# A macaron transformer block: gate projected first, weights fetched under the feed-forward, first unit scored at once, post-mix by head

## What was changed

The ten loads of the projection move into the DMA queue of the first feed-forward, the gate's first, with a semaphore of their own. The tiles come in the order gates, queries, keys and values. ScalarE reads a gate tile out of PSUM with Sigmoid and the bias at once, and VectorE scales all gates before the first query tile; the gate stores come before the query stores. The scores of attention's first unit are written into one pair of PSUM banks and staged by one activation into a tile that no other unit uses at that time; TensorE waits for the pool's memset only behind the first mix. The columns of the post-mix matrix are ordered head by head, so that the value matmuls read four neighbouring numbers at a time instead of every sixteenth.

```diff
-        def ffn(b, phase):
+        def ffn(b, phase, fetch_next=None):
...
                     sp.dma_start(w_dn[:, :, :], w_dn_dram).then_inc(weights_in, 16)
+                    if fetch_next:
+                        fetch_next(sp)
...
+            def fetch(sp):
+                sp.dma_start(w["vkqg".index("g")][:, :], wg).then_inc(gate_weights_in, 16)
+                with nc.allow_non_contiguous_dma(reason="a kilobyte of per-channel constants"):
+                    sp.dma_start(bias[:, :], bg.rearrange("(a p) -> p a", p=P)).then_inc(gate_weights_in, 16)
+                    for k in range(2):
+                        sp.dma_start(hscale[k * DH:(k + 1) * DH, :], head_scale.rearrange(
+                            "(a k) -> k a", k=2)[k:k + 1, :].to_broadcast([DH, PAIRS])).then_inc(gate_weights_in, 16)
+                for kind, src in (("q", wq), ("k", wk), ("v", wv)):
+                    sp.dma_start(w["vkqg".index(kind)][:, :], src).then_inc(inputs_in, 16)
+                sp.dma_start(memk[:, :], mem_k).then_inc(inputs_in, 16)
+                sp.dma_start(memv[:, :], mem_v).then_inc(inputs_in, 16)
+                sp.dma_start(w_o[:, :, :], wo.rearrange("(a p) n -> p a n", p=P)).then_inc(inputs_in, 16)
...
-                tiles = ([(kind, c, m) for c, (_, m) in enumerate(chunks(J)) for kind in "kv"]
-                         + [(kind, c, P) for c in range(NT) for kind in "qg"])
+                tiles = ([("g", c, P) for c in range(PAIRS)] + [("q", c, P) for c in range(NT)]
+                         + [(kind, c, m) for c, (_, m) in enumerate(chunks(J)) for kind in "kv"])
...
+                    dve.wait_ge(gate_weights_in, 16 * 4)
+                    for p in range(PAIRS):
+                        dve.wait_ge(g_sig, p + 1)
+                        v.tensor_scalar(gates[:, p, :], gates[:, p, :], hscale[:, p:p + 1], None,
+                                        ALU.mult).then_inc(g_ready, 1)
...
-                            a.activation(gates[:, c, :], proj[:, n % 3, :], ACT.Identity,
-                                         bias=bias[:, c:c + 1]).then_inc(g_copied, 1)
+                            act.wait_ge(gate_weights_in, 16 * 4)
+                            a.activation(gates[:, c, :], proj[:, n % 3, :], ACT.Sigmoid,
+                                         bias=bias[:, c:c + 1]).then_inc(g_sig, 1)
...
-                    act.wait_ge(g_copied, PAIRS)
-                    for p in range(PAIRS):
-                        a.activation(gates[:, p, :], gates[:, p, :], ACT.Sigmoid).then_inc(g_sig, 1)
...
-                    pe.wait_ge(inputs_in, 16 * 10)
+                    pe.wait_ge(gate_weights_in, 16 * 4)
...
+                    def stage_all(n):
+                        act.wait_ge(qk_ready, 1)
+                        a.activation(stage_first.rearrange("p (a k) n -> p k a n", k=2),
+                                     qk_ps[:, :, 0:PAIRS * n].rearrange("p k (a n) -> p k a n", n=n),
+                                     ACT.Copy).then_inc(qk_staged, 1)
+                        staged[0] += 1
...
-                                steps = attnT[0:m, c, s0:s0 + G, :].rearrange("p q (i h) -> p (q i) h", h=H)
+                                steps = attnT[0:m, c, s0:s0 + G, :].rearrange("p q (b x) -> p (q b) x", b=2)
...
-                                                steps[..., h], start=(c == 0 and h < 2),
+                                                steps[..., HALF * h:HALF * h + HALF], start=(c == 0 and h < 2),
...
-                    pe.wait_ge(zeroed, 1)
-                    for p in range(PAIRS):
-                        scores(0, p)
+                    def scores_at_once(n):
+                        for p in range(PAIRS):
+                            for c in range(2):
+                                for k in range(2):
+                                    ins = te.matmul(qk_ps[64 * c:64 * c + 64, k, n * p:n * (p + 1)],
+                                                    qT[64 * k:64 * k + 64, p, :],
+                                                    kT[64 * k:64 * k + 64, p, n * c:n * (c + 1)], start=True, stop=True)
+                        ins.then_inc(qk_ready, 1)
+                        made[0] += 1
+
+                    scores_at_once(half[0])
                     for p in range(4):
                         scores(1, p)
                     mix(0)
+                    pe.wait_ge(zeroed, 1)
...
-                        o = H * (i % (G // 2))
-                        sp.dma_start(dst[H * i:H * (i + 1), o:o + H], src).then_inc(mixes_in, 16)
+
+                        k = i % (G // 2)
+                        at = slice(H * k, H * k + H) if dst is mix_pre else slice(k, H * (G // 2), G // 2)
+                        sp.dma_start(dst[H * i:H * (i + 1), at], src).then_inc(mixes_in, 16)
```

More of the change, by code:

```diff
@@ L382, in _, with project_inputs, project @@
                         down(t)
-        def project(b, kT, v_sb, qT, w_o):
-            with ExitStack() as f:
[L390 to L394, removed]
+        def project_inputs(f, w_o):
+            w = [sb(f, f"p_w{n}", [P, HD]) for n in "vkqg"]
+            memv = sb(f, "p_memv", [MEM, HD])
+            memk = sb(f, "p_memk", [MEM, HD])
+            bias = sb(f, "p_bias", [P, PAIRS])
+            hscale = sb(f, "p_hscale", [P, PAIRS])
+            gate_weights_in = sem("p_gate_weights_in")
+            inputs_in = sem("p_weights_in")
+            def fetch(sp):
[10 more added lines that the diff above has]
+                sp.dma_start(w_o[:, :, :], wo.rearrange("(a p) n -> p a n", p=P)).then_inc(inputs_in, 16)
+            return (w, memv, memk, bias, hscale, gate_weights_in, inputs_in), fetch
+        def project(b, kT, v_sb, qT, w_o, inputs):
+            with ExitStack() as f:
+                w, memv, memk, bias, hscale, gate_weights_in, inputs_in = inputs
                 stats = sb(f, "p_stats", [P, NT, 6])
@@ L409, in project @@
                 turned = ps(f, "p_turned", [P, 2 * BANK])
-                inputs_in = sem("p_weights_in")
                 dve_step = sem("p_dve_step")
@@ L428, in project @@
                 first_queries_in = sem("p_first_queries_in")
-                g_copied = sem("p_g_copied")
                 g_sig = sem("p_g_sig")
@@ L444, in _ @@
                 def _(sp):
[L445 to L454, removed]
+                    for p in range(PAIRS):
+                        sp.wait_ge(g_ready, p + 1)
+                        sp.dma_start(gate_dram[:, p, :], gates[:, p, :]).then_inc(g_stored, 16)
                     for c in range(NT):
-                        sp.wait_ge(turned_read, len(chunks(J)) + c + 1)
+                        sp.wait_ge(turned_read, c + 1)
                         for k in range(2):
@@ L462, in _ @@
                             sp.dma_start(qT[:, :, :], q_dram[0]).then_inc(first_queries_in, 16)
-                    for p in range(PAIRS):
-                        sp.wait_ge(g_ready, p + 1)
-                        sp.dma_start(gate_dram[:, p, :], gates[:, p, :]).then_inc(g_stored, 16)
+                    sp.wait_ge(inputs_in, 16 * 6)
                     sp.wait_ge(g_stored, 16 * PAIRS)
@@ L477, in _ @@
                                std_ready).then_inc(xn_ready, 1)
-                    dve.wait_ge(inputs_in, 16 * 10)
+                    dve.wait_ge(gate_weights_in, 16 * 4)
[3 more added lines that the diff above has]
+                                        ALU.mult).then_inc(g_ready, 1)
                     for k, n in enumerate(normed):
@@ L496, in _ @@
                                                op1=ALU.mult).then_inc(rows_ready, 1)
-                    for p in range(PAIRS):
-                        dve.wait_ge(g_sig, p + 1)
-                        v.tensor_scalar(gates[:, p, :], gates[:, p, :], hscale[:, p:p + 1], None,
-                                        ALU.mult).then_inc(g_ready, 1)
                 @block.scalar
@@ L528, in _ @@
                         elif kind == "g":
-                            act.wait_ge(inputs_in, 16 * 10)
-                            a.activation(gates[:, c, :], proj[:, n % 3, :], ACT.Identity,
-                                         bias=bias[:, c:c + 1]).then_inc(g_copied, 1)
+                            act.wait_ge(gate_weights_in, 16 * 4)
+                            a.activation(gates[:, c, :], proj[:, n % 3, :], ACT.Sigmoid,
+                                         bias=bias[:, c:c + 1]).then_inc(g_sig, 1)
                         else:
@@ L564, in slot_free @@
                         elif kind == "g":
-                            pe.wait_ge(g_copied, c + 1)
+                            pe.wait_ge(g_sig, c + 1)
                         else:
@@ L581, in _ @@
                             slot_free(n - 3)
+                        if n == PAIRS:
+                            pe.wait_ge(inputs_in, 16 * 6)
                         for s in range(2):
@@ L608, in attention, with width_of @@
             with ExitStack() as f:
```

(37 more changed lines are left out.)

## What the kernel has to compute

```python
# x: (2, 1024, 128)
x = x + 0.5 * ffn(layernorm(x))
x = x + attn(layernorm(x))
x = x + 0.5 * ffn(layernorm(x))

def attn(x):
    q, k, v = heads(x @ Wq), heads(x @ Wk), heads(x @ Wv)
    k, v = concat([mem_k, k]), concat([mem_v, v])        # 4 memory positions
    dots = einsum('bhid,bhjd->bhij', l2norm(q), l2norm(k)) * 10
    dots = einsum('hg,bgij->bhij', W_pre_th, dots)       # pre-mix of heads
    dots = causal_mask(dots)
    dots = where(dots < top_k(dots, 64)[..., -1:], -max, dots)
    a = einsum('hg,bgij->bhij', W_post_th, softmax(dots))  # post-mix of heads
    out = einsum('bhij,bhjd->bhid', a, v) * head_scale
    return (merge(out) * sigmoid(x @ Wg + bg)) @ Wo
```

## Baseline

| what | value |
| --- | --- |
| time, median of 3 runs | 1965.86 us (1964.41 to 1967.84) |
| the profiled execution | 1965.05 us, span 1963.4 us |
| TensorE matmul busy | 1372.0 us (70%) |
| VectorE busy | 1400.9 us (71%) |
| ScalarE busy | 1216.0 us (62%) |
| GpSimd busy | 807.4 us (41%) |
| DMA moved | 189.43 MB |

### One profiled run, no edit

How to read it: one execution, slowest core, us unless ns; L and a number is a source line. 1 busy time by engine, 2 the same in 40 slices (tenths; PEclk the granted TensorE clock), 3 DMA queues, 4 the chain that set the end, 5 groups by cost and what they waited for, 6 DMA issues and landing times. The chain is left out here.

```text
span 1963.4 us, 59506 instructions
## 1 busy us (share of the span) xinstructions
PE 1372.0 (70%) x21817; PEld 913.6 (47%) x21817; DVE 1400.9 (71%) x4593; ACT 1216.0 (62%) x2769; POOL 807.4 (41%) x2223
## 2 busy tenths in 40 slices
PE   2489146677888888877443982567778888888765
PEld 1334134455555555557322441345555555556553
DVE  5736146778889998993856451567788899999847
ACT  1137345677889988873111472456778899898721
POOL 0000046666666665551000000566666766555400
PEclk9779556678889999877666795567779999988877
DMA  1102433455556666610011034334455666664100
GB/s 45 55 0 70 139 64 79 97 116 131 140 146 168 164 166 147 141 40 11 9 35 55 0 98 119 65 87 97 114 136 144 152 159 172 166 151 111 40 18 11
DMA packets 245593, 189.43 MB, mean 96 GB/s; under 512 B 117777, under 2 KB 241361, under 8 KB 245217
## 3 DMA queue, kind: packets, MB, share of 16 engines
q1 hardware_dynamic: 245216, 184.91, 38.4%
HBM read 94.62 MB, written 90.21 MB: 94 GB/s over the span
## 5 line engine op out<-in xcount | busy, mean ns | idle before, releaser
L870 POOL TENSOR_SCALAR a_first<-a_z_tab,a_sigma,a_mv 128x2 f32<-128x2 f32 x240 | 223.1, 929 | 260.9 <-DVE a_sigma L1062 258.1
L1301 PE MATMUL a_pv_ps<-a_attnT,v_sb 128*64 128x64 f32 (+2 forms) x5056 | 311.2, 293 | 0.7 <-ACT a_attnT_last L1179 0.7
L1301 PEld LDWEIGHTS a_pv_ps<-a_attnT,v_sb 128*64 128x64 f32 (+2 forms) x5056 | 285.3, 161 | 13.1 <-issue 4.5
L1273 PE MATMUL a_at_ps<-a_post,a_probs 64*64 64x64 f32 x10176 | 254.6, 252 | 18.0 <-ACT a_attnT L1179 14.4
L1226 PE MATMUL a_qk_ps<-kT,qT 64*64 64x257 f32 (+15 forms) x2176 | 212.4, 469 | 77.0 <-POOL a_probs L858 39.1
L1242 PE MATMUL a_mix_ps<-a_regrouped,mix_pre 64*64 64x4 f32 (+62 forms) x2064 | 209.5, 483 | 55.8 <-DMA a_regrouped<-score_scratch 51.1
L1179 ACT ACTIVATE a_attnT<-a_at_ps 128x1024 f32<-128x1024 f32 (+7 forms) x256 | 176.4, 689 | 82.3 <-PE a_at_ps L1273 81.1
L1273 PEld LDWEIGHTS a_at_ps<-a_post,a_probs 64*64 64x64 f32 x10176 | 212.4, 160 | 25.2 <-ACT a_attnT L1179 13.2
L945 DVE TENSOR_SCALAR_CACHE_REDUCE a_mixed<-a_mix_ps 128x20 f32<-128x20 f32 (+51 forms) x256 | 179.0, 699 | 46.3 <-PE a_mix_ps L1246 45.1
L1132 ACT ACTIVATE a_stage<-a_qk_ps 128x514 f32<-128x514 f32 (+15 forms) x272 | 161.7, 594 | 76.9 <-DMA score_scratch<-a_stage 41.1
L1155 ACT ACTIVATE a_unused<-a_mixed,a_negt 128x76 bf16<-128x76 f32 (+29 forms) x240 | 180.4, 752 | 44.1 <-POOL a_negt L878 42.7
(11 more groups left out here) (155 smaller groups left out, 2596.5 us busy)
## 6 DMA issues: line engine op xcount, KB each, us to landing
score_scratch<-a_stage SPq DMA_DIRECT2D x64, 128.5 KB, 2.5
q_scratch<-p_q_out SPq DMA_DIRECT2D x32, 256.0 KB, 3.5
gate_scratch<-p_gates SPq DMA_DIRECT2D x16, 512.0 KB, 3.9
a_gate_u<-gate_scratch SPq DMA_DIRECT2D x32, 256.0 KB, 3.8
score_scratch<-a_stage SPq DMA_DIRECT2D x32, 241.0 KB, 3.6
qT<-q_scratch SPq DMA_DIRECT2D x60, 128.0 KB, 2.7
score_scratch<-a_stage SPq DMA_DIRECT2D x32, 225.0 KB, 3.2
score_scratch<-a_stage SPq DMA_DIRECT2D x32, 209.0 KB, 3.2
```

Of the source, the lines that this page charges most:

```text
L870: g.tensor_scalar(first[:, k, :], z_tab[:, t, :], cell(sigma, t), mv[:, k, 0:1], ALU.mult, ALU.subtract).then_inc(threshold[0], 1)
L1273: ins = te.matmul(at_ps[64 * k:64 * k + 64, b, 64 * j:64 * j + 64], probs[half_rows, t % PROBS, a0 + 64 * k:a0 + 64 * k + 64], post[half_r ...
L1301: ins = te.matmul(pv_ps[64 * k:64 * k + 64, h // 2, :], v_sb[0:m, c, h * DH:(h + 1) * DH], steps[..., h], start=(c == 0 and h < 2), stop=( ...
```

## Measured

The edit saved 4.7% of the run time.

The changed kernel takes 1872.46 us (median of 4 runs, 1870.43 to 1874.6) against 1965.13 us before: a ratio of 0.9526 with a 95% interval of 0.951 to 0.9543.

What follows compares the result with a forecast made beforehand. The projection was taken as bound by TensorE once its clock is up. Terms -11.4 - 13.5 - 6 + 11.5, about -19 us per element, -38 in all, and 8 us more from value matmuls gave 1919 us, range 1888 to 1942.

Steps and rivals of the forecast that it cites:

- The value matmuls were taken for nearly free of penalty: Value matmuls at the end of attention: contiguous reads of post-mixed weights gain only 8 us over both elements.
- The cost of the slow clock at the start: Projection's first matmuls: half speed in both orders, 1136 ns against 596, so this term is nil.
- 11.5 us per element were to be given back: Projection's query tiles without gate matmuls filling gaps: 4.3 us per tile against 2.9 us of TensorE work, eight tiles lose 11.5.
- The wait for weights: Ahead of the projection: TensorE's 11.4 us wait for weights and constants nearly all goes, per element.
- the tail: Behind the projection: of TensorE's 19.5 us wait until the memset releases scores, 13.5 goes and 6 stays, per element.
- the first scores: Attention's first unit scored at once: most of the ping-pong with ScalarE goes, 6 us per element.
- A clock that stays low through gates and queries: Projection: TensorE idles between query tiles, each element loses 30 us instead of 11.5, near 1984 us; slower given 0.05.

## Review

### Why the prediction was right in its direction and wrong in its size

The change made the kernel faster, 1872.46 against 1965.13 us, where 1919 us was forecast. Of the missing 47 us the value matmuls account for some 30 (behind the first mix 18.9 us per element went, where 4 were forecast) and the projection, from its first matmul to its last copy of turned rows, for 14.

**The value matmuls were taken for nearly free of penalty: wrong, and the main cause of the miss.** The forecast counted 8 us for both elements, because 181 old value matmuls in 10 us, about 55 ns for 64 columns, are about the pace per column of matmuls that read neighbouring numbers; those of the output projection start 109 ns apart for 128 columns. That pace was no limit: in the changed kernel the value matmuls go at nearly twice the old pace where the clock is at 1.00. It should have compared them with matmuls of equal width. In the old profile 64 columns of the turning matmuls took 252 ns in the mean, those of the value matmuls 293:

```profile
L1273 PE MATMUL a_at_ps<-a_post,a_probs 64*64 64x64 f32 x10176 | 254.6, 252 | 18.0 <-ACT a_attnT L1179 14.4
```

The same 10 us held a second sign. In their first half the granted clock was 0.50 and in the second 1.00, and the old value matmuls went at one pace, 75 and 76 instructions in 4 us; the changed kernel has 80 and 146. After the change the value matmuls take 245 ns and 200.5 us of TensorE instead of 293 ns and 311.2 us. With the old post-mix order put back into the changed kernel, and nothing else, the time went from 0.9526 to 0.9708 of the kernel before: 36 us, the largest single part of the gain. What costs is how the moving operand is read: when the value matmuls of the changed kernel read every second number (two of each 16 bytes) the mean was 244 ns, with every fourth (one of each 16 bytes) 296 ns, as slow as with every sixteenth in the kernel before. The Trainium skill, in the page "SBUF — State Buffer", section "Door 1: The DMA port swizzle (why `[64,N]` ≈ `[32,N]`)", says that SBUF is read in lines of 16 bytes and that at least two reads out of a line are needed for the full pace. These two runs agree, with 244 and 296 ns.

**Where that gain lands was not looked at.** Over the whole span TensorE and VectorE were busy for nearly equal shares, 70% and 71%; that hid that the value matmuls come in about half of each unit's steps. Two such steps of a late unit took 15.2 us, with TensorE busy for 14.93, and take 10.9 us now. Another 5 us per element came from the values behind the last step, where TensorE works alone: 256 of them took 14.84 us and take 9.93.

**The cost of the slow clock at the start was called the same in both orders, and so put at nothing: wrong.** The old profile could show this cost for the old order alone. From the projection's first matmul to its last copy 11.5 us per element were to be given back, because the query tiles have no gate matmuls beside them any more, and 4.5 were. That loss was sized about right: up to the start of the last matmul, gates and queries of the second element took 35.3 us when they alternated and take 49.3 us one after the other, 14.0 more. Of these 3.1 are gates at the low clock (32 instructions in 16.9 us, and 13.8 at the 0.43 us of each at the high clock), so 10.9 are the queries'. But keys and values went from 53.5 to 44.5 us, and the chain behind the last matmul became 0.5 us shorter. The first tiles of keys and values, with the memory positions, had run at the low clock for 19 to 20 us when they came first; gates that come first run at it for 4 to 6 us. The wait for weights is not the reason: with the fetch moved alone the slow stretch stayed, and the gain was just the wait, 19 us for both elements. The memory positions are the reason: with their matmuls over 128 rows instead of four, 124 of them zero, the old order left the low clock after 3.5 us, its keys and values took 44.5 us too, and the kernel gained 21 us. In the changed kernel the matmuls over four rows come later, when the clock is up; in the second element it stayed at 1.00 through them and the mean of one is 640 ns instead of 1136, in the first it fell to 0.50 for 3.4 us among them, with TensorE busy all the while.

**The wait for weights, the tail and the first scores: right, the tail a little small.** The wait was put at 11.4 us per element and 10.7 went. Of the stretch behind the last copy and up to the first mix, 19.5 us were to go and 22.2 went: attention now starts 0.5 us after the projection's last copy, where separate sigmoids and gate stores took 16.9 us. The order of the projection alone, in the kernel before, was worth 27 us.

**A clock that stays low through gates and queries, the strongest way to a slower kernel, did not come.** TensorE idles between query tiles, but in the second element the granted clock was 1.00 in all windows of 5 us of the query tiles but one, which had 0.66.

The parts add up only about: 36 us for the value matmuls, 27 for the order, 19 for the fetch and, by the two traces, 11 for the first scores (5.7 us per element) make 93, and 92.7 were measured. Some 5 us are in this sum twice, since the order alone, with its loads still at the projection's start, already shortened the wait for weights by 2.5 us per element.

### What to carry to other kernels

When matmuls of equal width have different durations in one profile, look at how the moving operand is read before calling them equal; laying the producer's columns so that the reader gets runs of 16 bytes adds no instruction here, as only the columns of a constant matrix changed places. Matmuls that go at one pace at both levels of the granted clock are held by something that a higher clock doesn't mend; here it was the reading of their operand. A busy share over many steps hides bursts: look at the window of the steps in which the work is done. Where TensorE starts at the low clock, put matmuls over few rows behind those over 128, or pad them with rows of zero; here the padding alone was worth 21 us.

### What the hardware showed

A fully busy TensorE stayed at a granted clock of 0.50 (1.2 GHz) for 16 us while every second pair of its matmuls contracted over four rows, and for some 3 to 6 us more, and rose to 1.00 (2.4 GHz) some 3.5 us after the start when they contracted over 128 rows, 124 of them zero. That it rose so late was seen both after 11.4 us of idling and after 0.7. A clock that was up could also fall among such matmuls: in the first element of the changed kernel it did so for 3.4 us, with TensorE fully busy; in the second element it did not. That they lowered it was not tested. Two windows of the first element:

```profile
144.00:148.40 4.40, 4.40 (x12) 1.37 (x12) 1.65 (x3) 1.47 (x3) 0.00 (x0) 1.00 0.53 136
148.40:151.80 3.40, 3.40 (x9) 1.75 (x8) 2.23 (x4) 1.81 (x3) 0.00 (x0) 0.50 0.08 19
```

A matmul of 64 float32 columns took 245 ns with runs of four, 244 with a step of two numbers, 296 with a step of four and 293 with a step of sixteen: the cost came with one number out of each 16 bytes and did not grow with the distance. It shows at the high clock: 4 us held 146 instructions with runs of four and 76 with a step of sixteen at a granted clock of 1.00, 80 and 75 at 0.50. The steps of two and four were run once each.
